# Row-tiled self-attention with the softmax maxima joined to the queries on TensorE

### What does this kernel compute?

```python
# layer 2 (layers 0 and 3: the same without the mask)
score = jnp.einsum('bhqd,bhkd->bhqk', Q, K) / scale          # Q, K: (2, 16, 512, 8)
causal = jnp.tril(jnp.ones((1, 1, seq, seq), dtype=jnp.float32))
score = score - 10000000000.0 * (1.0 - causal)
score = score - jnp.max(score, axis=-1, keepdims=True)
weights = jax.nn.softmax(score, axis=-1)
attn = jnp.einsum('bhqk,bhkd->bhqd', weights, V)
```

### Which lines change?

- The three parts of a feature now lie in neighbouring rows, and the 8 features of a head fill one group of 32 rows: rows 0 to 2 of every four hold the parts, the fourth row holds ones in the keys and zeros in the queries. A score or maximum matmul contracts the 32 rows of its head, so no copy of the keys for each head is built. Score tiles take the heads in order 0, 1, 2, 3, the maxima in order 2, 3, 0, 1.
- The two parts of a negated maximum belong in rows 3 and 7 of each group. TensorE adds the query operand (times the identity) and the turned maxima in one PSUM bank, and one ScalarE copy writes the joined operand.
- One maximum tile follows each score tile, 20 tiles ahead; every fourth of them is preceded by one filler matmul.
- In the causal stage VectorE adds the mask while it takes the minimum of the negated scores, and Pool sets the probabilities above the diagonal to zero; the mask matmuls go.
- DMAs write keys once for each group of heads and queries for each unit; units run by sequence first. Constant rows and their clears go; the projection stage clears the new operands on Pool.

```diff
...
-    zeros = o_sums
+    max_cols = o_sums[:, :].rearrange("p (q c) -> p q c", q=QT)
...
+            @block.gpsimd
+            def _(pool):
+                pool.memset(x_lo[:, :].bitcast(F32), 0.0)
+                pool.memset(max_cols, 0.0)
+                pool.memset(KS[:, :, :, :].bitcast(F32), 1.0)
...
-        units = [(b, g) for g in range(4) for b in range(B)]
+        units = [(b, g) for b in range(B) for g in range(4)]
-        LEAD = 4
-        LAST = NG - LEAD
-        TURN = LAST + 3
-        START = 1
-        COPY, RESULT, FLUSH = 2, 5, 9
+        LEAD = NG + 4
+        TURN, JOIN = 13, 14
+        VALUES, COPY, RESULT, FLUSH = 3 if causal else 2, 4, 6, 9
+        Q_STACK, K_STACK = ("q_hi", "q_lo", "q_hi"), ("k_hi", "k_hi", "k_lo")
...
+        mask_row, masked_out = att_feat[:, 1, 0:HF], att_feat[:, 2:5, 0:HF]
+        probs_ready = kept if causal else exp_done
...
+        def q_base(u):
+            return x_lo[:, (u % 2) * HF:(u % 2 + 1) * HF]
+        def q_full(u):
             return QM[:, u % 2, :]
+        def keys_of(g):
+            return KS[:, g // 2, 2 * (g % 2):2 * (g % 2) + 2, :].rearrange("p a n -> p (a n)")
+        def keys(u):
+            return keys_of(units[u][1])[:, tokens(u)]
+        def row_group(j):
+            return slice(32 * j, 32 * j + 32)
+        def max_tile(n):
+            u, i = divmod(n, NG)
+            q, j = divmod(i, NJ)
+            return u, q, (j + 2) % NJ
+        def max_bank(n):
+            return n % FIRST_BANKS if n < NG else n % NX
+        def max_bank_free(n):
+            if n < NG:
+                return n - FIRST_BANKS + 1
+            return max(NG, n - NX + 1)
...
+                def load_queries(u):
+                    g = units[u][1]
                     if u >= 2:
-                        pool.wait_ge(*st_done.at((u - 1) * NG))
-                    for j in range(1, 4):
-                        pool.tensor_scalar(KS[0:96, s, j, :], k_base(g)[0:96, tok], K("stack")[0:96, j:j + 1],
-                                           None, ALU.mult).then_inc(*built.up())
+                        sp.wait_ge(*mt_done.at(u - 1))
+                    for c, name in enumerate(Q_STACK):
+                        sp.dma_start(q_base(u)[c:P:4, :].bitcast(F32),
+                                     parts[name][32 * g:32 * g + 32, tokens(u)].bitcast(F32)
+                                     ).then_inc(*q_loaded[u % 2].up(16))
+                def load_keys(g):
+                    for c, name in enumerate(K_STACK):
+                        sp.dma_start(keys_of(g)[c:P:4, :].bitcast(F32),
+                                     parts[name][32 * g:32 * g + 32, :].bitcast(F32)
+                                     ).then_inc(*k_loaded[g].up(16))
+                load_queries(0)
+                load_keys(0)
+                load_queries(1)
+                for g in range(1, 4):
+                    load_keys(g)
+                for u in range(2, NU):
+                    load_queries(u)
+            if causal:
+                @block.gpsimd
+                def _(pool):
+                    def keep_lower(u, n):
+                        kt, j = divmod(n, NJ)
+                        pool.wait_ge(*exp_done.at(u * NG + n + 1))
+                        p = probs[:, kt % 2, j, kt * P:(kt + 1) * P]
+                        pool.affine_select(out=p, in_=p, pattern=[[1, P]], base=0, channel_multiplier=-1,
+                                           compare_op=ALU.is_ge, fill=fill).then_inc(*kept.up())
+                    fill = pool.to_reg(0.0)
+                    for u in range(NU):
+                        for n in range(NG):
+                            keep_lower(u, n)
-                def max_step(u, i):
-                    j, q = divmod(i, QT)
-                    n = u * NJ * QT + i
-                    if q == 0:
-                        if j == 0:
-                            pe.wait_ge(*first_built.at(2 * u + 2))
-                        else:
-                            pe.wait_ge(*built.at(3 * u + j))
-                    if n >= NX:
-                        pe.wait_ge(*mx_used.at(n - NX + 1))
-                    keys = (q + 1) * P if causal else S
-                    kr = slice(0, 96)
-                    ins = pe.matmul(bank[:, MX_BANKS[n % NX], 0:keys], query_op(u, j)[kr, q * P:(q + 1) * P],
-                                    key_op(u, j)[kr, 0:keys], start=True, stop=True)
-                    if causal:
-                        ins = pe.matmul(bank[:, MX_BANKS[n % NX], q * P:(q + 1) * P], identb[:, :], causal_s[:, :],
-                                        start=False, stop=True, skip_group_check=True)
-                    ins.then_inc(*mx_done.up())
...
+                def max_step(n):
+                    u, q, j = max_tile(n)
+                    if n % NG == 0:
+                        pe.wait_ge(*q_loaded[u % 2].at(48 * (u // 2 + 1)))
+                        if u < 4:
+                            pe.wait_ge(*k_loaded[u].at(48))
+                    if max_bank_free(n) > 0:
+                        pe.wait_ge(*mx_used.at(max_bank_free(n)))
+                    if n >= LEAD and n % NJ == 0:
+                        keep_clock(pe, 1, max_bank(n))
+                    r, n_keys = row_group(j), (q + 1) * P if causal else S
+                    pe.matmul(bank[:, max_bank(n), 0:n_keys], q_base(u)[r, q * P:(q + 1) * P], keys(u)[r, 0:n_keys],
+                              start=True, stop=True).then_inc(*mx_done.up())
                 def turn_maxima(u):
                     pe.wait_ge(*mp_done.at(u + 1))
-                    misc_free(pe, u - 1)
+                    if u >= 2:
+                        pe.wait_ge(*on_done.at(u - 1))
+                    if u >= 5:
+                        pe.wait_ge(*fl_used.at(1))
+                    pe.matmul(bank[:, MISC, :], identr[:, :], q_base(u), start=True, stop=True)
                     for q in range(QT):
-                        ins = pe.transpose(bank[0:8, MISC, q * P:(q + 1) * P], max_parts[:, q, :].bitcast(F32), ident)
+                        ins = pe.matmul(bank[:, MISC, q * P:(q + 1) * P], max_cols[:, q, :], ident, start=False,
+                                        stop=True, skip_group_check=True)
                     ins.then_inc(*mt_done.up())
                 def scores(u, n):
                     kt, j = divmod(n, NJ)
                     m = u * NG + n
                     if n == 0:
-                        pe.wait_ge(*m_ready.at(u + 1))
+                        pe.wait_ge(*q_joined.at(u + 1))
                     if m >= NS:
                         pe.wait_ge(*exp_done.at(m - NS + 1))
-                    lo = kt * P if causal else 0
-                    st = bank[:, ST_BANKS[m % NS], :]
-                    ins = pe.matmul(st[:, lo:S], key_op(u, j)[:, kt * P:(kt + 1) * P], query_op(u, j)[:, lo:S],
-                                    start=True, stop=True)
-                    if causal:
-                        ins = pe.matmul(st[:, lo:lo + P], identb[:, :], causal_st[:, :], start=False, stop=True,
-                                        skip_group_check=True)
-                    ins.then_inc(*st_done.up())
+                    lo, r = kt * P if causal else 0, row_group(j)
+                    pe.matmul(bank[:, ST_BANKS[m % NS], lo:S], keys(u)[r, kt * P:(kt + 1) * P], q_full(u)[r, lo:S],
+                              start=True, stop=True).then_inc(*st_done.up())
...
-                    pe.wait_ge(*exp_done.at(u * NG + (kt + 1) * NJ))
+                    pe.wait_ge(*probs_ready.at(u * NG + (kt + 1) * NJ))
...
-                keep_clock(pe, 24, PVB)
-                for i in range(NG):
-                    max_step(0, i)
-                    keep_clock(pe, 1, PVB)
-                keep_clock(pe, 4, PVB)
+                keep_clock(pe, 20, PVB)
+                for n in range(NG):
+                    max_step(n)
+                    if n % NJ == NJ - 1:
+                        keep_clock(pe, 4, PVB)
                 turn_maxima(0)
-                keep_clock(pe, 4, PVB)
+                for n in range(NG, LEAD):
+                    max_step(n)
+                keep_clock(pe, 3, PVB)
                 for u in range(NU):
                     for n in range(NG):
                         scores(u, n)
-                        if n % NJ == 1 and u * QT + n // NJ >= 1:
+                        ahead = u * NG + n + LEAD
+                        if ahead < NU * NG:
+                            max_step(ahead)
+                        elif ahead == NU * NG:
+                            pe.wait_ge(*mx_used.at(NU * NG))
+                        elif n % NJ == VALUES:
+                            keep_clock(pe, 1, max_bank(0))
+                        if n % NJ == VALUES and u * QT + n // NJ >= 1:
                             values(*divmod(u * QT + n // NJ - 1, QT))
-                        if u + 1 < NU:
-                            for i in maxima_of(n):
```

(190 more changed lines are left out.)

24 lines of the change are left out of this document (4 added, 20 removed).

### Where does the old version spend its time?

The page is one execution under the profiler, slowest core; times in us unless marked ns, Lnnn a source line. Parts: engine busy times, 40 slices in busy tenths (PEclk is TensorE's granted clock), DMA queues, the critical chain, the costliest instruction groups (busy, mean ns, idle before and its releaser), DMA issues. The chain is left out here.

```text
span 1897.5 us, 22194 instructions
## 1 busy us (share of the span) xinstructions
PE 1644.4 (87%) x7477; PEld 1010.9 (53%) x7505; DVE 1240.6 (65%) x2558; ACT 909.9 (48%) x1617; POOL 545.4 (29%) x410
## 2 busy tenths in 40 slices
PE   6888799996888888878985998889999998899797
PEld 3443477772444444446873554776675766344443
DVE  5664699984677777755536553757786968666344
ACT  2665477772333333332222564335565756366422
POOL 3121233320233333332220321324343422422110
PEclk9999899996999999989668999879999999899979
DMA  6000101001222222210001200002010000300000
GB/s 203 17 1 1 67 34 45 34 1 34 67 67 67 67 67 67 67 34 4 1 10 48 55 1 7 1 1 79 12 45 12 34 1 1 67 1 1 1 1 11
DMA packets 28565, 63.17 MB, mean 33 GB/s; under 512 B 6667, under 2 KB 9125, under 8 KB 27941
## 3 DMA queue, kind: packets, MB, share of 16 engines
q1 hardware_dynamic: 28021, 60.59, 11.5%
q10 hardware_dynamic: 432, 1.18, 0.3%
HBM read 26.62 MB, written 0.52 MB: 14 GB/s over the span
## 5 line engine op out<-in xcount | busy, mean ns | idle before, releaser
L1167 DVE TENSOR_REDUCE neg_max<-bank 128x1 f32<-128x512 f32 (+3 forms) x384 | 215.1, 617 | 136.9 <-PE bank L1066 87.2
L1231 ACT ACTIVATE probs<-bank 128x512 f32<-128x512 f32 (+3 forms) x384 | 192.1, 544 | 113.9 <-PE bank L1097 74.5
L1747 PE MATMUL bank<-operands,KS 128*128 128x512 f32 x768 | 223.6, 400 | 12.9 <-DVE operands L1787 12.8
L1787 DVE TENSOR_TENSOR operands<-att_feat,operands 128x512 fp32r<-128x512 f32 x256 | 225.7, 882 | 0.6
L369 PE MATMUL bank<-consts,identb 128*128 128x512 bf16 x698 | 205.5, 434 | 19.6 <-PEq L534 14.5
L1730 PE MATMUL bank<-QM,KS 128*128 128x512 f32 x512 | 199.9, 393 | 0.0
L1797 DVE TENSOR_TENSOR att_feat<-att_feat,bank 128x512 f32<-128x512 f32 x256 | 175.2, 685 | 37.3 <-ACT att_feat L1771 27.7
L1049 POOL TENSOR_SCALAR KS<-att_feat,consts 96x512 fp32r<-96x512 f32 x72 | 111.5, 1563 | 282.4 <-PE bank L1097 149.1
L1747 PEld LDWEIGHTS bank<-operands,KS 128*128 128x128 f32 x768 | 140.0, 188 | 57.8 <-DVE operands L1787 29.2
L1097 PE MATMUL bank<-QM,KS 128*128 128x512 f32 (+3 forms) x384 | 144.9, 411 | 22.3 <-ACT QM L1212 20.1
L1066 PE MATMUL bank<-KS,QM 96*128 96x512 f32 (+3 forms) x384 | 155.3, 442 | 8.6 <-DVE neg_max L1167 5.5
(11 more groups left out here) (301 smaller groups left out, 2929.8 us busy)
## 6 DMA issues: line engine op xcount, KB each, us to landing
probs<-in_experts SPq DMA_DIRECT2D x32, 512.0 KB, 3.2
KS<-operands SPq DMA_DIRECT2D x96, 128.0 KB, 2.4
att_feat<-operands SPq DMA_DIRECT2D x63, 128.0 KB, 2.8
sel<-operands SPq DMA_DIRECT2D x48, 128.0 KB, 2.4
QM<-operands SPq DMA_DIRECT2D x24, 128.0 KB, 2.4
gate_parts<-operands SPq DMA_DIRECT2D x24, 128.0 KB, 2.4
weights<-in_weights SPq DMA_DIRECT2D x1, 2560.0 KB, 16.4
weights<-in_weights SPq DMA_DIRECT2D x1, 1992.0 KB, 7.7
```

Of the source, the lines that this page charges most:

```text
L1167: ins = dve.tensor_reduce(o, bank[:, MX_BANKS[n % NX], 0:keys], X_AXIS, ALU.max, negate=True)
L1231: act.activation(probs[:, kt % 2, j, lo:S], bank[:, ST_BANKS[m % NS], lo:S], ACT.Exp, scale=scale).then_inc(*exp_done.up())
L1747: ins = pe.matmul(bank[:, 6 + hf, :], weight_part(n, w)[:, fs], h_part[:, m % 4, x, :].bitcast(F32R), start=False, stop=(n == first + expe ...
L1787: dve.tensor_tensor(h_part[:, i % 4, 1, :].bitcast(F32R), h_buf[:, i % 3, :], h_part[:, i % 4, 0, :], ALU.subtract).then_inc(*lo_ok.up())
```

### How long did it take before?

| | |
|---|---|
| median of three times | 1893.84 us (1881.0 to 1897.45) |
| profiled execution, its own time | 1899.31 us |
| span of the profile | 1897.5 us |
| mean granted TensorE clock | 0.924 of full speed |
| PE busy | 1644.4 us, 87% of the span |
| VectorE (DVE) busy | 1240.6 us, 65% |
| ScalarE (ACT) busy | 909.9 us, 48% |
| Pool busy | 545.4 us, 29% |

### What did the forecast say?

The prediction took TensorE to set the pace in the unmasked stages and to be busy 99.4 of 105 us in the masked one; 1893.8 - 43 (two unmasked stages) - 24 (masked stage) gave about 1826 us, range 1780 to 1882.

### What happened to the run time?

New time over old: 1.0129, so slower.

The changed kernel took 1913.71 us in the median (1903.01 to 1925.28), against 1893.01 us: the ratio of the runs is 1.0129, with a 95% interval of 1.0083 to 1.0174. It became slower by about 1.3%. The profiled execution took 1925.28 us with a span of 1923.5 us, at a mean granted clock of 0.885 (0.924 before); it is the longest of the four, so some microseconds of what its trace shows may be its own. Ratios in this text leave out executions more than 1.5% above the fastest of their kernel, while medians are of all executions.

The account below looks back on a forecast made before the run.

Parts of the forecast that it names:

- The sum: Whole kernel: 1893.8 us less 43 for the two unmasked stages and 24 for the causal one, about 1826 us.
- the strongest way to a slower kernel: Unmasked stages: TensorE, now with gaps, falls to half clock; some 1950 us in all; slower had chance 0.11.
- Its price of about 19 us a unit: Unmasked stages at half clock: value-product bursts of 2.1 us and 0.48 us a matmul make about 19 us a unit.
- The total given for half clock in these stages: Whole kernel if TensorE falls to half clock in the unmasked stages: some 1950 us.
- The causal term: Causal stage: 256 mask matmuls go, Pool's 128 selects stay under the pace; 11.5 us a unit from about 14.5, saving 24 us.
- The unmasked terms: Two unmasked stages: overlapping row groups and less VectorE idling give 13 us a unit, saving 22 us a stage, 43 for two.
- The floors that were named: Unmasked stages, least time a unit: VectorE 11.8 us (16 x 0.683 plus 0.9 other work), ScalarE about 10.8 us.

### Why was the prediction wrong?

The forecast was 1826 us (1780 to 1882), with 0.11 for slower; the kernel went to 1914 us.

**The main cause.** The causal stage grew from 144.6 to 181.6 us because its score and maximum matmuls, now in groups of 32 rows, did not hold TensorE's granted clock: it was 0.52 of full speed in the middle of the stage, where it had been 1.00. With all 128 rows in these matmuls, and the instructions, their order, the waits and the fillers of the change as they are, the clock stayed full and the stage took 128.4 us in the one execution of that kernel (its results are other ones). With the old causal stage put back and the two others changed, the kernel took 0.9998 of the time before (0.9952 to 1.0044), so the loss lies in that stage.

**The failed step: the full clock was carried over.** The sum took each duration at the full clock of the stage before, where the causal stage then ran at 0.52; the half clock stood beside it as the strongest way to a slower kernel, and slower had a chance of 0.11. But the change took work of the full array out of this stage (256 mask matmuls, and the 128-row and 96-row score and maximum matmuls) and put narrow, overlapping matmuls in its place. At half clock a burst of value products took 1.94 us instead of 1.07, and the stage 1.17 us a tile instead of 0.87. So the outcome that was named came about, in the stage in which the largest gain a unit was expected. Its price of about 19 us a unit was near the mark (18.7 us measured). The total given for half clock in these stages, some 1950 us, is not: 19 us for 15.7 in two stages makes 1947 us, and 19 for 14.5 in the causal one adds 36 us. The half clock fell on the causal stage and on parts of the others.

**The start of the stage was not the cause.** The clock fell after a 2.33 us wait of TensorE. With that wait filled by twelve more fillers (matmuls whose results are not used) the clock fell all the same some microseconds later, and the stage took 175.9 us, at a clock of 0.58.

**The mask was not the cause.** Pool's selects took 0.29 us each, against 1.17 us a tile, and so stayed under the pace, as forecast. With the mask left out altogether, the stage still took 176.9 us at a clock of 0.56.

**The causal term was right in kind, without the row groups.** It said 11.5 us a unit instead of 14.5, and 24 us for the stage. The trace before has 103 tiles in 90 us, 14.0 us a unit; with all 128 rows the changed stage ran at 11.8 us a unit, and it took 16.2 us less than the stage before. So the rest of the change (the moved mask, the even maxima, the earlier joining, the operands that are no longer built) is worth about two thirds of the 24 us, without a share for each; the 32-row groups are the part that costs.

**The unmasked terms were too large.** The forecast was 13 us a unit and 22 us a stage. The row groups do overlap, three matmuls starting in the same hundredth of a microsecond, and these stages hold the full clock in their middle; there a unit took 14.0 us, where that window of before had 16.0. The floors that were named, 11.8 us a unit for VectorE and 10.8 for ScalarE, did not set this pace; they are also too high, since they multiply mean durations of instructions that overlap (88 maxima were busy for 54.6 us, 0.62 and not 0.683 each). At each change between 32-row work and the full array the weight loads were idle for about 0.24 us, which may have taken back part of the overlap; how much was not tried. The start of these stages lost the clock too: in layer 0 it was 0.50 from 50 to 60 us and 0.71 from 60 to 70 us, where it had been 1.00. And the gain holds only where scores and maxima run together. From the first exponential to the last maximum the stage of layer 0 gained 11.8 us (108.4 to 96.6), but its first exponential came 2.2 us later after the start of the projection, and the part after the last maximum took 3.6 us longer. That leaves 6.0 us, and 3.8 us in layer 3. In other executions with the same unmasked stages, that of layer 0 took 151.2 to 164.1 us, the two longest, 163.8 and 164.1 us, with its last 20 us at half clock; so its gain is not sure to be there.

**What the fillers can give.** With four fillers a key tile instead of one, and the start covered, the causal stage ran at the full clock nearly throughout and took 156.9 us. The 24.7 us less than 181.6 us are what the clock gave back less what the fillers cost, an estimated 21 us (three more fillers at 32 places delay the next matmul by 0.67 us each time). By that estimate 32-row matmuls at a full clock that cost nothing would take about 136 us. How much of the whole loss the fillers win back is not settled: the ratio to the time before is 0.9994 (0.9938 to 1.0050) in five of ten executions, and the median of all ten is 0.7% above it.

**What stays open.** With 128 rows the matmuls both use the whole height of the array and no longer start together. Which of the two keeps the clock was not tried; the values differ too, since each score there is a sum over four heads. Nor do 32-row matmuls always lose the clock: the unmasked stages use them with 512 columns each and ran at 1.00 from 75 to 150 us. What sets the causal stage apart (matmuls of 128 to 512 columns, the waits for the mask) was not separated, except that it lost the clock without the mask as well.

### What carries over to other kernels?

Where a change makes TensorE's work narrower or thinner, the clock is a term of the sum and not a footnote: price the stage at both levels, and do not take the full clock from a trace whose matmuls were of another shape. The busy share does not warn, since it was 94% at half clock; read the clock column window by window. And measure packing in row groups against the same order without it: in the causal stage here, plain 128-row matmuls (128.4 us) were faster than overlapping 32-row ones, with the half clock (181.6 us) and with the fillers that bring back the full one (156.9 us).

### What did the runs show of the hardware that was not expected?

The same stream of instructions ran at a granted clock of 1.00 with 128-row matmuls and at 0.52 with 32-row ones, and TensorE counted as busy for 98% and 94% of those windows. At full clock the 128-row version passed a tile in 0.737 us; the 32-row version with 96 more fillers needed 0.924 us. By the estimate above the further fillers are about 0.17 us of that, so that the overlap of row groups gained nothing visible over plain 128-row matmuls in this stage.
